# Pair products of eight rows in two rings and a square, with PSUM banks filled across rows

**Trace summary.** The page is one execution under the profiler, slowest core; times in us unless marked ns, Lnnn a source line. Parts: engine busy times, 40 slices in busy tenths (PEclk is TensorE's granted clock), DMA queues, the critical chain, the costliest instruction groups (busy, mean ns, idle before and its releaser), DMA issues.

```text
span 739.9 us, 13701 instructions
## 1 busy us (share of the span) xinstructions
PE 662.0 (89%) x4649; PEld 461.3 (62%) x4649; DVE 555.4 (75%) x512; ACT 527.2 (71%) x753; POOL 203.4 (27%) x149
## 2 busy tenths in 40 slices
PE   1249975999999959999999869999999999999987
PEld 0126643666666647776666557776666677776576
DVE  4059872877889948888889838888899899998223
ACT  2348863888988838788988738788988877778501
POOL 6748882000788600000888500000000000001000
PEclk9999996999999989999999979999999999999975
DMA  3131214001111342221111332220025412100120
GB/s 68 53 142 51 60 41 175 35 33 43 44 47 52 106 143 76 81 73 32 50 47 47 146 100 74 83 72 32 16 55 123 116 48 56 51 18 15 38 31 1
DMA packets 67083, 47.62 MB, mean 64 GB/s; under 512 B 25502, under 2 KB 60318, under 8 KB 66527
## 3 DMA queue, kind: packets, MB, share of 16 engines
q1 hardware_dynamic: 61759, 28.05, 14.2%
q0 software_dynamic: 5280, 18.98, 7.9%
HBM read 21.24 MB, written 10.88 MB: 43 GB/s over the span
## 4 chain that ended last, share of the span: by engine, by line
PE 57%; POOL 25%; issue 7%; DMA 7%; ACT 2%; DVE 0%; SPq 0%; ACTq 0%; DVEq 0%; POOLq 0%
POOL rows L303 25%; PE ps L673 22%; PE ps L666 12%; PE ps_sc L700 12%; PE ps_y L716 4%; PE ps L687 2%; DMA rows<-in_tbl_dram,ids_sb 2%; DMA square_scratch<-square 2%; PE ps_y L787 1%; ACT emb L481 1%; PE ps L746 1%; DMA pick<-diag 1%; PE ps_sc L787 1%; DMA rows_scratch<-rows 1%; PE ps L756 1%
## 5 line engine op out<-in xcount | busy, mean ns | idle before, releaser
L531 ACT ACTIVATE fm<-ps,attn_b_sb 128x660 f32<-128x660 f32 (+1 forms) x384 | 321.4, 848 | 138.5 <-PE ps L673 137.5
L357 DVE TENSOR_TENSOR low<-prod_s,high 128x1320 fp32r<-128x1320 f32 x128 | 196.3, 1533 | 95.4 <-ACT high L539 82.5
L303 POOL DMA_INDIRECT rows<-in_tbl_dram,ids_sb x132 | 193.4, 1465 | 212.7 <-DMA stage<-rows 165.6
L350 DVE TENSOR_TENSOR prod_s<-emb 128x1320 f32<-128x1320 f32 (+3 forms) x130 | 195.6, 1505 | 0.0
L666 PE MATMUL ps<-prod_d,wT 128*128 128x396 f32 x512 | 193.4, 501 | 1.4 <-DVE prod_d L350 1.4
L539 ACT ACTIVATE high<-prod_s 128x660 fp32r<-128x660 f32 x256 | 191.7, 750 | 1.9 <-DVE prod_s L350 1.9
L673 PE MATMUL ps<-high,w_hi 128*128 128x330 f32 x512 | 149.2, 373 | 4.3 <-ACT emb L481 1.6
L350 DVE TENSOR_TENSOR prod_d<-emb 128x792 f32<-128x792 f32 (+3 forms) x130 | 125.3, 964 | 33.5 <-ACT emb L481 33.5
L700 PE MATMUL ps_sc<-fm,pick 128*32 128x264 f32 x2048 | 141.5, 394 | 1.1 <-ACT fm L531 1.0
L673 PEld LDWEIGHTS ps<-high,w_hi 128*128 128x128 f32 x512 | 82.3, 192 | 68.5 <-ACT fm L531 32.0
L673 PE MATMUL ps<-low,w_hi 128*128 128x330 f32 x512 | 120.5, 317 | 0.0
(11 more groups left out here) (66 smaller groups left out, 198.4 us busy)
## 6 DMA issues: line engine op xcount, KB each, us to landing
rows_scratch<-rows POOLq DMA_DIRECT2D x4, 2112.0 KB, 6.8
pick<-diag SPq DMA_DIRECT2D x128, 64.0 KB
yrows<-rows_scratch SPq DMA_DIRECT2D x42, 148.5 KB
stage<-rows SPq DMA_DIRECT2D x24, 256.0 KB, 2.3
rows<-in_tbl_dram,ids_sb POOLq DMA_INDIRECT x132, 2.5
ymat<-square_scratch SPq DMA_DIRECT2D x126, 12.8 KB
emb<-rows_scratch SPq DMA_DIRECT2D x2, 709.5 KB
square_scratch<-square POOLq DMA_DIRECT2D x3, 280.5 KB, 7.2
```

The source lines that it names most:

```text
L303: return pool.indirect_dma_start(out=rows[:, f, :], out_offset=None, in_=tables[f], in_offset=bass.IndirectOffsetOnAxis(ap=ids_sb[:, t, f: ...
L350: return nc.vector.tensor_tensor(o, a, b, ALU.mult)
L357: nc.vector.tensor_tensor(low[:, q, :], prod_s[:, q, :], high[:, q, :], ALU.subtract).then_inc(s_low, 1)
L531: nc.scalar.activation(dst, src, ACT.Relu, bias=attn_b_sb[:, 0:1]).then_inc(s_relu, 1)
```

**Old kernel.**

- median of 3 runs: 734.33 us (733.47 to 734.83)
- profiled execution: 741.74 us, span 739.9 us, mean granted clock 0.961
- TensorE matmul busy: 662.0 us (89%)
- VectorE busy: 555.4 us (75%)
- ScalarE busy: 527.2 us (71%)
- GpSimd busy: 203.4 us (27%)
- 60 to 200 us: TensorE, VectorE, ScalarE busy: 125.66, 103.42, 107.02 of 140 us
- 500 to 690 us: the same: 189.38, 167.61, 154.36 of 190 us
- 690 to 740 us: the same, and clock: 42.62, 12.41, 10.41 of 50 us, 0.73

**Reference program.**

```python
e = jnp.stack([tbl_0[ids[:, 0]], ..., tbl_32[ids[:, 32]]], axis=1)      # 512 x 33 x 128
row, col = np.triu_indices(33, k=1)
inner = x[:, row] * x[:, col]                                           # 512 x 528 x 128
fm = relu(einsum('bpd,ad->bpa', inner, attn_W) + attn_b)
scores = einsum('ba,bpa->bp', gnn_feature, fm)
attn = softmax(scores, axis=1)
attn_output = einsum('bp,bpd->bd', attn, inner) * 100.0
z = concatenate([gnn_feature, attn_output], axis=1)
h = concatenate([z, gnn], axis=1)
h = maximum(h @ W_top1 + b_top1, 0.0)
h = maximum(h @ W_top2 + b_top2, 0.0)
y = h @ W_top3
```

**Patch.** A step is now eight rows, and all 64 steps are unrolled. The 33 fields lie in two rings of 17 (the 17th field stands in both): each ring gives 8 x 17 pairs by shifts, and the first 16 fields by the last 16 give a 16x16 block. The 4224 product columns of a step lie in one buffer; 3024 are split into high and low parts and go in chunks of 432 columns, 1200 go as float32 (two chunks of 384, one of 432), whatever row they belong to. PSUM for this is one ring of three double banks, which also takes the transposes (eight fields at a time, straight from the gathered rows, with no staging copy) and the weighted sums (32 rows at a time, four to a matmul of 128x128). The low parts and most of fm have one buffer instead of two; high has two. The scores' weights are written by ScalarE into a zeroed window instead of being loaded by DMA. The diff, its removed lines and the loads left out:

```diff
+HALF = 17
+TURNS = HALF // 2
+RING = 2 * HALF - 1 - TURNS
+PLACES = 2 * (HALF + TURNS)
+SIDE = FIELDS - HALF
+COLS = SIDE * 2
+STEP = 8
+STEPS = TILE // STEP
+ALL = TILES * STEPS
+KPAIR = HALF * TURNS
+KB = 2 * KPAIR
+RB = SIDE * SIDE
+PAIRS = KB + RB
+KCOLS = STEP * KB
+RCOLS = STEP * RB
+WIDE = KCOLS + RCOLS
 BANK = 512
+NS = 432
+ND = 384
+SPLITS = 7
+FIRST = 3 * NS
+SPLIT = SPLITS * NS
+HELD = SPLIT + NS
+LATE = WIDE - HELD
+LATE_ROW = STEP - LATE // RB
+SLOTS = 3
+PARTS = 5
+LEAD = 6
+XGROUP = 8
+XGROUPS = -(-FIELDS // XGROUP)
+YBATCH = 4
...
+        emb = [sb(f"emb{i}", [128, TILE * PLACES]) for i in range(2)]
+        prod = sb("prod", [128, 2, WIDE])
+        high = sb("high", [128, 2, SPLIT], f32r)
+        low = sb("low", [128, SPLIT], f32r)
+        fm = sb("fm", [128, HELD])
+        fm_late = sb("fm_late", [128, 2, LATE])
+        pick = sb("pick", [128, 2, STEP, WINDOW])
...
+        ps = ctx.enter_context(nc.psum_tensor("ps", [128, 2 * SLOTS, BANK], f32))
...
+        emptied = [(s_copied, n + 1) for n in range(LEAD)]
+        for m in range(ALL):
+            emptied.append((s_relu, PARTS * m + 1))
+            if y_step(m) is not None:
+                emptied.append((s_ymul, YSTEPS * (m // STEPS - 1) + y_step(m) + 1))
+            if x_group(m) is not None:
+                emptied.append((s_copied, LEAD + XGROUPS * (m // STEPS) + x_group(m) + 1))
+            emptied += [(s_relu, PARTS * m + part + 1) for part in range(1, PARTS)]
+        def place(m, part):
+            sides = sum(has_side(n) for n in range(m)) + (has_side(m) if part > 0 else 0)
+            return LEAD + PARTS * m + part + sides
...
+            def multiply_rings(m):
+                t, k = divmod(m, STEPS)
+                if k == 0:
+                    dve.wait_ge(s_copied, LEAD + XGROUPS * t)
+                wait(dve, s_high2, m - 1)
+                wait(dve, s_low2, m - 1)
...
+                nc.vector.tensor_tensor(o, a, b, ALU.mult).then_inc(s_mult_k, 1)
+            def multiply_sides(m):
+                t, k = divmod(m, STEPS)
+                wait(dve, s_main, PARTS * (m - 2) + 2)
...
+                nc.vector.tensor_tensor(o, a, b, ALU.mult).then_inc(s_mult_r, 1)
+            def low_first(m):
+                dve.wait_ge(s_mult_k, m + 1)
+                dve.wait_ge(s_high1, m + 1)
+                wait(dve, s_main, PARTS * (m - 1) + 3)
+                nc.vector.tensor_tensor(low[:, 0:FIRST], prod[:, m % 2, 0:FIRST], high[:, m % 2, 0:FIRST],
+                                        ALU.subtract).then_inc(s_low1, 1)
+            def low_rest(m):
+                dve.wait_ge(s_mult_r, m + 1)
+                dve.wait_ge(s_high2, m + 1)
+                wait(dve, s_main, PARTS * m)
+                nc.vector.tensor_tensor(low[:, FIRST:SPLIT], prod[:, m % 2, FIRST:SPLIT], high[:, m % 2, FIRST:SPLIT],
+                                        ALU.subtract).then_inc(s_low2, 1)
...
+            multiply_rings(0)
+            multiply_sides(0)
+            for m in range(ALL):
+                t, k = divmod(m, STEPS)
+                if m + 1 < ALL:
+                    multiply_rings(m + 1)
+                low_first(m)
+                if m + 1 < ALL:
+                    multiply_sides(m + 1)
+                low_rest(m)
+                if t > 0 and k == 0:
                     softmax_max(t - 1)
+                if t > 0 and k == 1:
                     softmax_scale(t - 1)
+                if y_step(m) is not None:
+                    at = banks(side_place(m))
+                    y_products(t - 1, y_step(m), ps[:, at:at + 2, :])
+                    y_sum(t - 1, y_step(m))
...
+                to = f if f < SIDE else PLACES // 2 + f - SIDE
+                if f % SIDE == 0 and f < 2 * SIDE:
+                    copy(0, n, to + HALF)
+                if f == SIDE:
+                    copy(0, 1, SIDE)
+                copy(0, n, to).then_inc(s_copied, 1)
...
+            def relu(m, part):
+                n = PARTS * m + part
+                at = banks(place(m, part))
+                act.wait_ge(s_main, n + 1)
+                if part == 0:
+                    wait(act, s_scores, m - 1)
+                    dst, n = fm_late[:, m % 2, :].rearrange("p (c n) -> p c n", c=2), ND
+                elif part == 1:
+                    wait(act, s_scores, m)
+                    dst, n = AP(tensor=fm, offset=0, ap=[[HELD, 128], [SPLIT, 2], [1, NS]]), NS
+                else:
+                    first = (2 * part - 3) * NS
+                    dst, n = fm[:, first:first + 2 * NS].rearrange("p (c n) -> p c n", c=2), NS
+                nc.scalar.activation(dst, ps[:, at:at + 2, 0:n], ACT.Relu, bias=attn_b_sb[:, 0:1]).then_inc(s_relu, 1)
+            def high_first(m):
+                act.wait_ge(s_mult_k, m + 1)
+                wait(act, s_main, PARTS * (m - 2) + 3)
+                wait(act, s_low1, m - 1)
+                nc.scalar.activation(high[:, m % 2, 0:FIRST], prod[:, m % 2, 0:FIRST], ACT.Copy).then_inc(s_high1, 1)
+            def high_rest(m):
+                act.wait_ge(s_mult_r, m + 1)
+                wait(act, s_main, PARTS * (m - 1))
+                wait(act, s_low2, m - 1)
+                nc.scalar.activation(high[:, m % 2, FIRST:SPLIT], prod[:, m % 2, FIRST:SPLIT],
+                                     ACT.Copy).then_inc(s_high2, 1)
...
+            high_first(0)
+            high_rest(0)
+            for m in range(ALL):
+                t, k = divmod(m, STEPS)
+                relu(m, 0)
+                if m + 1 < ALL:
+                    high_first(m + 1)
+                if t > 0 and k == 0:
+                    scores_out(t - 1)
+                if x_group(m) is not None:
+                    emb_copies(t + 1, x_group(m), side_place(m))
+                if m + 1 < ALL:
+                    high_rest(m + 1)
+                picks(m)
+                if t > 0 and k == 1:
+                    exponentials(t - 1)
+                for part in range(1, PARTS):
+                    relu(m, part)
...
+            def slot_free(at):
+                if at >= SLOTS:
+                    s, n = emptied[at - SLOTS]
+                    pe.wait_ge(s, n)
...
+            def split(m, bank, a, c):
+                w, part = ((w_hi, high[:, m % 2, :]), (w_hi, low[:, :]), (w_lo, high[:, m % 2, :]))[a]
+                return nc.tensor.matmul(ps[:, bank, 0:NS], w[:, :], part[:, c * NS:(c + 1) * NS],
+                                        start=(a == 0), stop=(a == 2))
+            def late_columns(m):
+                at = place(m, 0)
+                pe.wait_ge(s_mult_r, m + 1)
+                slot_free(at)
+                for c in range(2):
+                    last = direct(m, banks(at) + c, HELD + c * ND, ND)
+                last.then_inc(s_main, 1)
+            def mixed_columns(m):
+                at = place(m, 1)
+                slot_free(at)
+                direct(m, banks(at) + 1, SPLIT, NS)
+                pe.wait_ge(s_low1, m + 1)
+                for a in range(3):
+                    last = split(m, banks(at), a, 0)
+                last.then_inc(s_main, 1)
+            def split_columns(m, part):
+                at = place(m, part)
+                if part == 3:
+                    pe.wait_ge(s_low2, m + 1)
+                slot_free(at)
+                for a in range(3):
+                    for c in range(2):
+                        last = split(m, banks(at) + c, a, 2 * part - 3 + c)
+                last.then_inc(s_main, 1)
+            def score(m):
+                t, k = divmod(m, STEPS)
+                pe.wait_ge(s_relu, PARTS * (m + 1))
+                pe.wait_ge(s_pick, m + 1)
+                if k == 0:
+                    wait(pe, s_sc_out, t)
+                for u in range(2):
+                    row = 2 * k + u
+                    for c in range(2):
...
+                            last = nc.tensor.matmul(ps_sc[32 * g:32 * g + 32, c, 0:(KB, RB)[c]],
+                                                    pick[:, m % 2, j, WINDOW // 2 - row:WINDOW - row], src,
+                                                    start=(row == 0), stop=(row == 31))
+                last.then_inc(s_scores, 1)
...
+            for m in range(ALL):
+                t = m // STEPS
+                late_columns(m)
+                if m > 0:
+                    score(m - 1)
+                if y_step(m) is not None:
+                    step, h = y_step(m), y_step(m) % 2
+                    loads = 2 * (t - 1) + step // 2 + 1
+                    pe.wait_ge(s_yrows[h], 16 * loads)
+                    pe.wait_ge(s_ymat[h], 16 * YBATCH * loads)
+                    slot_free(side_place(m))
+                    at = banks(side_place(m))
+                    y_multiply(t - 1, step, ps[:, at:at + 2, :], yrows[:, h, :, :], ymat[:, h, :, :])
+                if x_group(m) is not None:
+                    transposes(t + 1, x_group(m), side_place(m))
+                mixed_columns(m)
```

(206 more changed lines are left out.)

499 lines of the change are left out of this document (123 added, 376 removed).

**After the run.** The edit saved 9.2% of the run time.

The changed kernel takes 668.23 us (median of 10 runs, 668.01 to 669.36) against 734.61 us (733.32 to 743.03): ratio 0.9082, 95% interval 0.9051 to 0.9112. The forecast of 718 us (696 to 740) was 50 us too high. The profiled execution took 668.12 us, its span is 666.3 us. Executions of the kernel before fall into two groups, at 733 to 736 us and at 742 to 744 us, and the profiled one (741.74 us) is of the second.

The account below looks back on a forecast made before the run. TensorE was taken to bound the kernel from about 50 to 695 us; 734 us, minus 33 (about 13 in 64 steps, 20 in load waits), plus 17 (start 5, copies 12), gave 718 us, range 696 to 740.

Parts of the forecast that it names:

- The columns: TensorE's matmuls per eight rows: four-pass columns 1584 to 1200, minus 0.64 us; three-pass columns 2640 to 3024, plus 0.54 us.
- The joints: TensorE's steps of eight rows: somewhat fewer weight switches of scores and passes, put at minus 0.1 us.
- The load waits: TensorE's waits in first side passes, 15.8 and 12.2 us: staging copy gone, 8 us kept for the square, 20 us saved.
- The copies: ScalarE's embedding copies, about 13 us per tile in five steps with little room: stalls of 4 us a tile, 12 us in all.
- The start: First step computes whole products of eight rows before its low parts: main loop starts some 5 us later.
- The closed loop: Each step loops through three engines, with single buffers and queued relus: 0.6 us lost per step gives 756 us; slower, chance 0.18.
- The tail: The kernel's end, after the main loop: forecast to stay as it is, with no gain or loss.

**Why the prediction was wrong.**

The direction was right, the size was not: 718 us was forecast, 668 measured. The main cause of the gain is two things of about equal weight. TensorE's plain work on eight rows (without transposes and weighted sums) fell from 8.77 to 8.25 us, 33 us in 64 steps. And the three quads that waited for loads in the middle of the kernel lost the 34 us that they took beyond their neighbours. Three steps of the prediction failed: it put the joints between matmuls at minus 0.1 us a step, it kept part of the load waits, and it added stalls for copies that had cost as much before.

- **The columns** were sized well. The prediction put 384 columns fewer in four passes at minus 0.64 us and 384 more in three passes at plus 0.54 us. By start times, 24 float32r matmuls of 330 columns came 0.153 us apart and 21 of 432 come 0.197 us apart, 3.67 and 4.13 us: plus 0.46 us, and with the 0.64 as forecast the net is minus 0.18 us in a step, 11 us in all.
- **The joints** (what a step takes beside its columns, where one kind of matmul follows another) were the step that failed most. The prediction set "weight switches somewhat fewer" at minus 0.1 us, without rows to work it out from. Eight rows before had two blocks of score matmuls (128x32 tiles) between matmuls of 128x128; the change has one block of sixteen. What is left of a step beside its columns fell by 0.34 us, 22 us in all. It was shown: with the scores of the changed kernel put back into two blocks, everything else kept, its plain step grew from 8.25 to 8.60 us and the kernel from 668.2 to 679.3 us; the steps with transposes got shorter, which is why the whole grew by 11 us only. How often float32r and float32 matmuls change places is not it: with the 432 float32 columns moved inside the float32r run the step stayed at 8.25 us. Before, the scores started 0.40 us behind the last pair of passes, and the second pair behind the scores 0.41 us after the first, where pairs within a run are 0.31 us apart. The Trainium skill, TensorEngine Tiling (Array Packing), section Tiling Modes, says that a change of tiling mode drains TensorE. The traces agree with a cost there, about 0.35 us for one more block of scores; that it is the tile shape, and not something else in which scores differ, no run separates.
- **The load waits** went whole. The prediction kept 8 of 28 us, for the square's way through DRAM, and took the waits at their listed length. The three quads that held them were 34 us longer than their neighbours. Behind each wait TensorE also ran at the lower of its two clocks (1.2 GHz in place of 2.4) for some microseconds: granted 0.83 from 120 to 130 us of the kernel before, 0.67 from 260 to 270 and 0.63 from 430 to 440, and pairs of passes right behind the staging wait came 0.55 us apart in place of 0.31. In the changed kernel it was 1.0 from 60 us to the end of the main loop.
  - Two of the waits came from a queue, not from the data's path through DRAM: the square was complete at 232.7 us, and its store was issued at 255.65 us, behind 33 gathers on POOL's queue. With the stores of the square alone issued from ScalarE's queue, the kernel before lost both waits and took 711.9 us instead of 734.4. The change stores the square from SyncE's queue.
  - The third was put down to the staging copy, and that is not what the trace shows. The copy left at 117.16 us, when the last gather, issued at 114.48 us, had landed, and TensorE went on at 119.58 us: about 10 of the 12.2 us were a wait for the gathers. In the changed kernel the last gather is issued at 117.82 us, no earlier. But its transposes begin with row 72 of a tile, at 132.34 us, where they began with row 40, at 97.33 us, and each group waits for its own eight fields, where all groups but the first waited for all 33. With the side work of the kernel before begun 8.7 us later the wait was 4.3 us shorter and the time 6 us. Which of the later start, the waits by group and the missing copy would do alone was not tried.
- **The copies** were expected to stall 12 us more. The prediction counted some 13 us of ScalarE copies per tile against the change, at the price of copies ahead of the main loop, and set nothing off for those that it replaces. The kernel before already spent 13.1 us per tile on them in its main loop (16 copies of two fields at 0.62 us, one of 0.40 us, four repeats at 0.71 us); the changed kernel spends 7.5 us (six at 1.12 us, two at 0.40 us). The steps that transpose eight fields are 1.1 to 2.3 us longer than plain ones, and some stalls are among this (TensorE waits 5.8 us in all for drains), but side work, softmax, first and last step together take 53 us where they took 52.
- **The start** was right: 4.7 us later, forecast 5.
- **The closed loop** of three engines, the strongest case for slower, did not lose 0.6 us a step: plain steps are even to 0.04 us. It is near, though: with two PSUM slots in place of three the same order takes 8.88 us a step and 722.2 us in all, which would have left a gain of 12 us. The third slot of the ring has no place in the prediction.
- **The tail** was forecast to stay; its profile is 11.3 us shorter, but 7 of these come from a lower clock in the profiled execution of the kernel before (741.74 us, against a median of 734.61); some 4 us are left, by this difference, and their cause is open.

The terms side by side, in us over the whole kernel:

| | forecast | measured |
|---|---|---|
| columns | -6 | -11 |
| joints | -6 | -22 |
| load waits | -20 | -34 |
| copies; measured: all side work, softmax, first and last step | +12 | +1 |
| start | +5 | +4.7 |
| tail | 0 | -4 |
| sum | -16 (rounded) | -65 of the 66 measured |

**What to carry to other kernels.**

Price a TensorE step from start to start, with its joints, and take the difference between that and the columns as a term of its own: here it was larger than the change in columns. Keep matmuls of another tile shape in one block where the order allows it, and see that PSUM has a slot to spare before drained groups are put back to back. When a wait names a DMA, look at when its data was complete, what the DMA itself waited for, and what stood ahead of it in the issuing queue. When work is replaced, set what the old form cost against the new one, in the rows of the same stretch.

**What the runs showed beyond this.**

In the profiled execution of the kernel before, a wait of 1.9 us of TensorE in the tail was followed by 20 us at granted clock 0.53 and 0.50 (1.2 GHz). In the changed kernel 1.1 us at the same place was not, and the clock stayed at 0.98 or more to 660 us (2.4 GHz). In the kernel before with its square stored at once 1.7 us was not either, with the clock at 1.0 for the next 10 us. No run shows what decides it.

And a TensorE that is nearly always busy was no proof of a full one, as matmuls overlap in the records. With the scores of the kernel before put ahead of both split groups it was busy in 25.60 of 26 us (684 to 710), and its quads took 4.71 us in place of 4.38. With two PSUM slots in the changed kernel it was busy in 49.09 of 50 us (75 to 125), and its steps took 8.88 us in place of 8.25, with 0.5 us of waits listed in the stretch. Only the distances from start to start showed these losses.
